# Vision-transformer tower: the variance sum of the embedded images four PE steps later

### What is the reference?

```python
tokens = einsum('npi,di->npd', patches, W_map) + b_map      # 768 -> 192
tokens = concatenate([cls, tokens], axis=1) + positional    # 197 rows
mean = mean(tokens, axis=(-2, -1)); var = var(tokens, axis=(-2, -1))   # one of each per image
x = (tokens - mean) / sqrt(var + 1e-5) * ln_w + ln_b
h = tokens + softmax(q(x) k(x)^T / 4) v(x)                  # 12 heads of 16
h = h + attention(layernorm(h)) @ w_proj + b_proj           # 12 heads of 16
h = h + layernorm(ffn(layernorm(h)))                        # 192 -> 128 -> 192 -> 192
```

### Which lines change?

The matmul that sums `e_img` over the partitions moves on PE from behind the scores of step 7 to behind those of step 11 of the second core. Its reader on DVE moves from behind the maxima of step 12 to behind those of step 15. Nothing else is different.

```diff
@@ embedded_images (DVE) @@
                     dve.wait_ge(sq_done, i + 3)
                     nc.vector.tensor_tensor(e_img[:], sq_img[:], mv_img[:, :, :, 1],
                                             ALU.add).then_inc(e_done, 1)
-                if step == 12:
+                if step == 15:
                     k, count = B.job("var")
                     dve.wait_ge(full[k], count)
                     nc.vector.tensor_scalar(var_img[:], work[k][:, 0:IMGS], LN_EPS, None,
@@ work_2 (PE) @@
                     if B.e and step == 2:
                         pe.wait_ge(mvimg_done, NT * (i + 3))
                         image_sum(B, "mean", lambda T: mv_img[0:ROWS[T], T, :, 0])
-                    if B.e and step == 7:
+                    if B.e and step == 11:
                         pe.wait_ge(e_done, i + 3)
                         image_sum(B, "var", lambda T: e_img[0:ROWS[T], T, :])
```

### Where does the old version spend its time?

How to read it: one execution, slowest core, us unless ns; L and a number is a source line. 1 busy time by engine, 2 the same in 40 slices (tenths; PEclk the granted TensorE clock), 3 DMA queues, 4 the chain that set the end, 5 groups by cost and what they waited for, 6 DMA issues and landing times.

```text
span 4493.1 us, 118697 instructions
## 1 busy us (share of the span) xinstructions
PE 4190.8 (93%) x37256; PEld 3036.1 (68%) x37256; DVE 2858.2 (64%) x8798; ACT 2498.7 (56%) x6081; POOL 2116.8 (47%) x2759
## 2 busy tenths in 40 slices
PE   6999999999999999999999999999999999999986
PEld 4666676667667666666766676676676666667663
DVE  3666666666666666666666666666666666666662
ACT  1455655555555555555555555555555565555554
POOL 3445444444544454454454444445444544544432
PEclk8999999999999999999999999999999999999997
DMA  4344454454445445445444544454454454444431
GB/s 97 77 78 78 79 75 78 74 76 82 74 72 84 76 66 86 80 65 82 74 76 77 75 79 74 74 84 74 70 85 77 65 84 76 71 80 75 77 53 26
DMA packets 384896, 337.45 MB, mean 75 GB/s; under 512 B 51792, under 2 KB 376528, under 8 KB 376528
## 3 DMA queue, kind: packets, MB, share of 16 engines
q1 hardware_dynamic: 384848, 336.83, 45.5%
HBM read 81.23 MB, written 19.37 MB: 22 GB/s over the span
## 4 chain that ended last, share of the span: by engine, by line
PE 73%; DVE 9%; ACT 8%; issue 7%; POOL 3%; SPq 1%; DVEq 0%; DMA 0%; ACTq 0%; POOLq 0%
PE av_bank L944 13%; PE work L1030 11%; PE work L929 10%; PE mx_bank L893 10%; PE work L988 7%; PE work L999 6%; PE work L955 5%; PE work L975 4%; ACT probs L511 3%; DVE maxes L653 3%; PE work L1010 2%; ACT xn L553 2%; PE work L1130 2%; PE work L1018 2%; POOL rstd L400 1%
## 5 line engine op out<-in xcount | busy, mean ns | idle before, releaser
L653 DVE TENSOR_REDUCE maxes<-mx_bank 128x2 f32<-128x394 f32 (+1 forms) x3072 | 1641.3, 560 | 969.6 <-PE mx_bank L893 955.4
L511 ACT ACTIVATE probs<-work 128x394 f32<-128x394 f32 (+1 forms) x3072 | 1349.6, 501 | 711.6 <-PE work L929 709.4
L893 PE MATMUL mx_bank<-stack_k,stack_q 96*128 96x197 bf16 (+1 forms) x6144 | 1065.7, 262 | 68.0 <-DVE maxes L653 39.5
L929 PE MATMUL work<-stack_q,stack_k 99*128 99x197 bf16 (+1 forms) x6144 | 1005.2, 261 | 41.4 <-ACT probs L511 32.7
L383 POOL TENSOR_TENSOR parts<-rest,ones 128x394 bf16<-128x394 f32 x384 | 323.5, 842 | 1220.3 <-DVE rest L696 1220.1
L893 PEld LDWEIGHTS mx_bank<-stack_k,stack_q 96*128 96x128 bf16 (+1 forms) x6144 | 568.8, 110 | 319.4 <-DVE maxes L653 183.0
L929 PEld LDWEIGHTS work<-stack_q,stack_k 99*128 99x128 bf16 (+1 forms) x6144 | 546.4, 109 | 342.5 <-ACT probs L511 195.6
L944 PE MATMUL av_bank<-probs,val 128*32 128x197 f32 x12288 | 738.9, 367 | 9.6 <-ACT probs L511 1.3
L1030 PE MATMUL work<-const,xin 128*128 128x192 f32 (+1 forms) x3072 | 546.0, 328 | 0.7 <-DVE down_b L643 0.7
L944 PEld LDWEIGHTS av_bank<-probs,val 128*32 128x32 f32 x12288 | 342.5, 117 | 240.6 <-ACT probs L511 78.1
L1030 PEld LDWEIGHTS work<-const,xin 128*128 128x128 f32 (+1 forms) x3072 | 457.7, 167 | 28.0 <-DVE down_b L643 1.2
(11 more groups left out here) (120 smaller groups left out, 5943.0 us busy)
## 6 DMA issues: line engine op xcount, KB each, us to landing
xin<-x_dram SPq DMA_DIRECT2D x64, 1182.0 KB, 5.2
stack_q<-parts SPq DMA_DIRECT2D x768, 98.5 KB, 3.6
stack_k<-parts SPq DMA_DIRECT2D x768, 98.5 KB, 4.9
stack_q<-parts SPq DMA_DIRECT2D x768, 49.2 KB, 4.4
stack_k<-parts SPq DMA_DIRECT2D x768, 49.2 KB, 2.4
out_dram<-res SPq DMA_DIRECT2D x64, 192.0 KB
out_dram<-res SPq DMA_DIRECT2D x64, 103.5 KB
const<-const_dram SPq DMA_DIRECT2D x1, 3683.0 KB, 12.0
```

The source lines that it names most:

```text
L511: nc.scalar.activation(probs[0:ROWS[T], q % 2, T, 2 * hp:2 * hp + 2, :], sc_bank[step % len(RING)][0:ROWS[T], 0:2 * S].rearrange("p (h s) ...
L653: nc.vector.tensor_reduce(maxes[0:ROWS[T], 2 * b + T, h:h + 2], mx_bank[step % 2][0:ROWS[T], 0:2 * S].rearrange("p (h s) -> p h s", h=2), ...
L893: last = nc.tensor.matmul(mx_bank[step % 2][0:ROWS[T], h * S:(h + 1) * S], part(stack_q[s], KS, h0 + h, b, COLS[T]), part(stack_k[s], KS, ...
L929: last = nc.tensor.matmul(sc_bank[step % len(RING)][0:ROWS[T], h * S:(h + 1) * S], part(stack_k[s], KM, h0 + h, b, COLS[T]), part(stack_q[ ...
```

### How long did it take before?

| what | value |
|---|---|
| median of 3 runs | 4499.99 us |
| the profiled execution's own time | 4494.87 us |
| span of the profiled execution | 4493.1 us |
| mean granted TensorE clock | 0.943 |
| PE busy | 4190.8 us, 93% |
| DVE busy | 2858.2 us, 64% |
| ACT busy | 2498.7 us, 56% |
| POOL busy | 2116.8 us, 47% |
| share of the chain that ended last | PE 73%, DVE 9%, ACT 8%, issue 7% |
| PE work L1018 waiting for DVE e_img L743 | 87.5 us in 64 times, longest 1.7 us |
| PE mx_bank L893 waiting for DVE maxes L653 | 39.5 us in 88 times, longest 2.1 us |

### What was predicted before the run?

PE, busy 93% of the span, was taken to bound the kernel. 2.33 + 2.4 - 0.5 - 0.2 = 4.0 us per unit, 64 times, is 256 us, less a little: 4255 us forecast, range 4215 to 4345 us.

### What happened to the run time?

Run time went down by 5.8%.

The kernel with the change took 4239.28 us, the median of 4 runs (4232.62 to 4240.52), against 4500.19 us before (4499.27 to 4500.64): a ratio of 0.9418, with a 95% interval of 0.9403 to 0.9433. That is 260.9 us less.

A forecast was written before the change was run, and what follows sets the result against it.

The forecast's parts named there:

- PE bounds that part, and that its own stall is what the change takes away: Second core, step 7: PE, busy 93% of the span, waits 1.36 us for e_img per unit, 87.5 us in 64 units.
- the slow clock behind the stall is a second price: Behind PE's wait at step 7 the granted clock is 0.50, 1.2 GHz instead of 2.4, so the stall seems paid twice.
- Its size, 2.33 us, read from the first core: First to fourth product of probabilities and values: 9.57 us in the second core, 7.24 in the first; 2.33 us per unit saved.
- 2.4 us from the scores of step 7 to the first product: Second core: this stretch takes 2.69 us, should be about 0.3 without sum and wait; 2.4 us per unit saved.
- The sum comes back at full clock for 0.5 us, and DVE's lag costs 0.2 us: At step 11 the moved sum costs about 0.5 us and DVE's small operations between maxima 0.2 us, per unit.
- 64 times, less a little for shorter waits elsewhere (256 less 11 us): Net 4.0 us per unit, 64 times, gives 256 us, less a little for shorter waits opening elsewhere.
- The later variance costs nothing: POOL's xl is ready at 2024.87, PE transposes it at 2034.04; the shorter core takes some 4 of 9 us slack.
- The rival that the clock falls all the same, for the thin work: Thin work around step 7 lowers the clock anyway; only the stall comes back, about 4410 us; no chance of its own given.

### Why was the prediction right?

The kernel went from 4500.19 to 4239.28 us, and 4255 us were forecast. The main cause is that TensorE no longer waits for e_img at step 7 of the second core, a wait that was paid twice. Of the 4.34 us that each unit of two images became shorter (68.27 to 63.93 us), about 3 us were the slower matmuls at 1.2 GHz behind the wait, and about 1.34 us the wait itself.

- **That PE bounds that part, and that its own stall is what the change takes away.** Right. The wait was 87.5 us in 64 times before, and 1.2 us after. PE was busy for 187.1 us less with the same instructions.
- **That the slow clock behind the stall is a second price.** Right, and it is shown apart from the change: with the wait left in place and two unused matmuls of 1.48 us put into it, the clock stayed at full and the kernel took 4320.2 us. That is 180.2 us of the 260.9, or 69%. The other 80.7 us, 31%, are about the idle time. The kernel before shows it too: in a unit where the clock did not fall behind the same 1.36 us, the unit took 65.35 us instead of 68.27.
- **Its size, 2.33 us, read from the first core, which has the same products and no stall.** That term held: from the first to the fourth product took 7.23 us with the wait filled, 7.25 us behind an unfilled wait at full clock, 7.24 us in the first core, and 9.57 us before. The rest of the clock's price, some 0.7 us a unit, stood in the matmuls between the wait and the first product, and the forecast had it in its next term.
- **2.4 us from the scores of step 7 to the first product.** A little small: 2.69 us became 0.10 us, not 0.3, so 2.6 us.
- **The sum comes back at full clock for 0.5 us, and DVE's lag costs 0.2 us.** Together 0.7 us were taken off. Between the first and the fourth product the new kernel takes 0.6 us more than the core without the sum (7.84 to 7.24 us), 0.17 us of it a wait for the maxima. In all 4.33 us came off at this place where 4.0 were forecast.
- **64 times, less a little for shorter waits elsewhere (256 less 11 us).** What had to come off was rather 15 us, and for another reason: 262.3 us of span are 60 times 4.34 us, 4 less than 64. Half of the shortfall lies in the first two units, beside a pipeline not yet full, where almost nothing was gained; the other half in three units of the kernel before (sums at 317.0, 382.3 and 447.7 us) in which the clock did not fall or fell only briefly, so that there was less to gain. The forecast took the slow clock to follow every wait. A term per unit 0.33 us too small (some 21 us over the kernel) and a deduction some 5 us too small ran against each other and left 16 us: that the sum came out so near is in part luck.
- **The later variance costs nothing.** Right. POOL still took the variance without idle time, and its result was ready 5.0 us before PE transposed it (9.2 us before). The half of the change on DVE, the reader at step 15 instead of 12, gives and takes nothing: with the sum alone moved on PE the kernel took 4237.11 us.
- **The rival that the clock falls all the same, for the thin work.** It didn't: none of the slow stretches is left between 140 and 4060 us, where 55 stood before. But it has a grain of truth. With e_img made two steps earlier and the sum left at step 7, PE had no wait for e_img, only waits of 0.24 and 0.36 us for maxima, and the clock still fell 16 times in 3840 us; that kernel took 4287.15 us. The change is better than this cure at the same place by 47.9 us, about half of it the slow stretches and half 0.37 us in each unit. The likely reasons are that DVE isn't asked for the mean too early, and that at step 11 a product stands just ahead of the sum; the second wasn't tested.

What decides in which units the clock falls is open. With e_img made one step earlier PE waited 0.53 us in nearly every unit, and the clock fell 13 times between 140 and 3980 us, though the wait and the work around it are the same in each unit. It isn't random there: from 1605 us on it fell in every fourth unit. Even behind the full wait of 1.36 us it stayed up twice in 61.

### What carries over to other kernels?

A wait of TensorE is worth more than its length where the granted clock drops behind it: look at the clock in the stretches after each repeated wait, and price the slow stretch against the same work elsewhere in the trace, best of all against a unit in which the clock stayed up. To know how much is the clock, fill the wait with unused matmuls; if the kernel gets faster, the clock was a cost. Then move the instruction that waits behind independent work that is already there, and check the slack of whoever needs its result.

### What did the runs show of the hardware?

- In the kernel before, 1.36 us of idle time on PE were followed by about 7 us at 1.2 GHz in 58 of 61 units with a full pipeline, by a stretch half as long in one, and by none in two. The drop showed in the very next stretch: 1.00 from 2015 to 2016 us, 0.57 from 2016 to 2017, 0.50 from there to 2022.
- With e_img made one step earlier, a wait of 0.53 us was followed by a drop 13 times between 140 and 3980 us, and in the other units not at all; with e_img made two steps earlier, waits of 0.24 and 0.36 us close together 16 times.
- The same instructions, in one execution, came with and without the drop.
- About 7 us at 1.2 GHz cost 2.9 us of a unit (68.27 against 65.35 us); about half of that, with e_img made two steps earlier, cost 1.4 us (65.7 against 64.30 us).
- 1.48 us of matmuls whose result nobody reads, in the place of 1.36 us of idle time, made the kernel 4.0% faster (ratio 0.9601).
